# Transposing probabilities and rounded gelu values by DMA in halves of 2048 columns in place of TensorE

### What does this kernel compute?

```python
xn = layernorm(x)                                   # x: 4 x 4096 x 1024
q, k, v = xn @ Wq.T + bq, xn @ Wk.T + bk, xn @ Wv.T + bv
q, k = rope(q), rope(k)
attn = softmax(q @ k.T / sqrt(512)) @ v
h = qlinear(layernorm(xn) * gamma + beta, w1, b1)   # 1024 -> 4096
ffn = qlinear(gelu(h), w2, b2)                      # 4096 -> 1024
out = x + attn + ffn
# qlinear: rows rounded to 8-bit steps by their largest magnitude,
# weights rounded to -1, 0, 1 by their mean magnitude
```

### What was edited?

SP issues two transposing DMAs for each tile, of 2048 columns each, from `pr` to a new tile `pt`. In the feed-forward tiles VectorE takes off the rounding constant ahead of that (`centre`). The transposes on TensorE and the copies on ScalarE are gone, and so is their pair of PSUM banks, which the front gets: it has four banks, and runs three chunks ahead of the second product. SP's loads of weights are put between the transposing DMAs, and the DMA scratch is set to 8192.

```diff
-    nc = bass.Bass("TRN2", target_bir_lowering=False, detect_race_conditions=False)
+    nc = bass.Bass("TRN2", target_bir_lowering=False, detect_race_conditions=False,
+                   dynamic_dma_scratch_size=8192)
...
-            ptb = [sb(es_b, f"ptb{i}", [128, 512], BF16) for i in range(2)]
+            pt = sb(es_b, "pt", [128, 4096], BF16)
...
-            FB, TB, OB, VB = pb[0:2], pb[2:4], pb[4:6], pb[6:8]
+            FB, OB, VB = pb[0:4], pb[4:6], pb[6:8]
...
# SP
+                    def transpose(t, h):
+                        if t < 16:
+                            e.wait_ge(p_ex, 8 * t + 4 * h + 4)
+                        else:
+                            e.wait_ge(p_ce, 8 * (t - 16) + 4 * h + 4)
+                        if t:
+                            e.wait_ge(p_pv, 8 * (t - 1) + 4 * h + 4)
+                        e.dma_start_transpose(
+                            out=pt[:, h * 2048:(h + 1) * 2048].rearrange("p (s q) -> p s q", s=16),
+                            in_=pr[:, h * 2048:(h + 1) * 2048]).then_inc(p_tr[h], 16)
...
+                    for u in range(11):
+                        stage(u)
+                    for i in range(32):
+                        if i == 16:
+                            for c in range(7):
+                                e.wait_ge(p_pv, 8 * 15 + c + 1)
+                                e.dma_start(out=w2s[c], in_=w2q_d[c]).then_inc(p_w2[c], 16)
+                        transpose(i, 0)
+                        if i == 16:
+                            e.wait_ge(p_pv, 8 * 15 + 8)
+                            e.dma_start(out=w2s[7], in_=w2q_d[7]).then_inc(p_w2[7], 16)
+                        transpose(i, 1)
+                        if i:
+                            follow(i - 1, 7)
+                        for c in range(7):
+                            follow(i, c)
...
# TensorE
                     def second(t, c):
-                        k = 8 * t + c
-                        e.wait_ge(p_tev, k + 1)
+                        e.wait_ge(p_tr[c // 4], 16 * (t + 1))
...
-                        for c in range(1, 8):
-                            if c >= 2 and i + 1 < 32:
-                                front(i + 1, c)
-                            if i >= 0:
-                                transposes(i, c)
-                                second(i, c - 1)
-                        if i >= 0:
-                            second(i, 7)
+                        for c in range(8):
+                            if i >= 0:
+                                second(i, c)
+                            if c + 3 < 8 and i + 1 < 32:
+                                front(i + 1, c + 3)
...
# VectorE
+                    def centre(t, c):
+                        e.wait_ge(p_qz, 8 * (t - 16) + c + 1)
+                        e.tensor_scalar(out=pr[:, c * 512:(c + 1) * 512], in0=prh[:, c * 512:(c + 1) * 512],
+                                        scalar1=-MAGIC, scalar2=None, op0=ALU.add).then_inc(p_ce, 1)
...
                                 e.scalar_tensor_tensor(out=xr[j % 2][:, h * 512:(h + 1) * 512], in0=OB[h][:],
                                                        scalar=stc(SC2 + t % 2), in1=xr[j % 2][:, h * 512:(h + 1) * 512],
                                                        op0=ALU.mult, op1=ALU.add).then_inc(p_od, 1)
+                        if i >= 16:
+                            centre(i, 0)
+                            centre(i, 1)
                         for c in range(8):
...
                                 hidden_evict(i + 1, c)
                                 if c:
                                     hidden_max(i + 1, c - 1)
+                            if i >= 16 and c < 3:
+                                centre(i, 2 * c + 2)
+                                centre(i, 2 * c + 3)
...
# ScalarE
                     def quant(t, c):
                         e.wait_ge(p_sx, t - 15)
-                        if c == 0:
-                            e.wait_ge(p_tr, 8 * t)
+                        e.wait_ge(p_tr[c // 4], 16 * t)
...
-                    def evict(t, c):
...
```

More of the change, by code:

```diff
@@ L487, in build_nc @@
             p_sx = sem("p_hidden_scale_made")
-            p_p = sem("p_probs_made")
-            p_tr = sem("p_transposed")
-            p_tev = sem("p_transposes_evicted")
+            p_ex = sem("p_probs_made")
+            p_qz = sem("p_hidden_rounded")
+            p_ce = sem("p_hidden_centred")
+            p_tr = [sem(f"p_half_transposed{i}") for i in range(2)]
             p_pv = sem("p_second_chunk_done")
@@ L527, in stage, with spill @@
                         e.dma_start(out=wst[u % 3], in_=src).then_inc(p_ws[u % 3], 16)
[L529 to L533, removed]
+                    def spill(k):
                         e.wait_ge(p_wq, k + 1)
                         e.dma_start(out=wdst(k), in_=wof[k % 2]).then_inc(p_sp[k % 2], 16)
-                    e.wait_ge(p_sp[0], 16 * 32)
@@ new lines, in follow @@
+                    def follow(i, c):
+                        for k in abs_chunks(i, c):
+                            stage(8 + k + 3)
+                        k = quant_chunk(i, c)
+                        if k is not None:
+                            if k + 3 < 64:
+                                stage(72 + k + 3)
+                            spill(k)
+                    for u in range(11):
[14 more added lines that the diff above has]
+                            follow(i, c)
+                        if i == 14:
+                            e.wait_ge(p_sp[0], 16 * 32)
+                            e.wait_ge(p_sp[1], 16 * 32)
+                            for c in range(8):
+                                e.wait_ge(p_f, 8 * 15 + c + 1)
+                                e.dma_start(out=w1s[c], in_=w1q_d[c]).then_inc(p_w1[c], 16)
+                                if c == 0:
+                                    e.dma_start(out=stg[:], in_=d["b1_bc"]).then_inc(p_b1, 16)
@@ L600, in front @@
                         k = 8 * t + c
-                        if k >= 2:
-                            e.wait_ge(p_fev, k - 1)
+                        if k >= 4:
+                            e.wait_ge(p_fev, k - 3)
                         if c == 0 and t >= 2:
@@ L607, in front @@
                         for j in range(8):
-                            mm = e.matmul(FB[k % 2][:], tin[t % 2][:, j * 128:(j + 1) * 128],
+                            mm = e.matmul(FB[k % 4][:], tin[t % 2][:, j * 128:(j + 1) * 128],
                                           (big0[:, c * 4096 + j * 512:c * 4096 + (j + 1) * 512] if t < 16
@@ L612, in front @@
                         mm.then_inc(p_f, 1)
-                    def transposes(t, c):
-                        k = 8 * t + c
[L616 to L625, removed]
                     def second(t, c):
-                        k = 8 * t + c
-                        e.wait_ge(p_tev, k + 1)
+                        e.wait_ge(p_tr[c // 4], 16 * (t + 1))
                         if c == 0 and 1 <= t <= 16:
@@ L637, in second @@
                             for h in range(2):
-                                mm = e.matmul(OB[h][:], ptb[k % 2][:, s * 128:(s + 1) * 128],
+                                mm = e.matmul(OB[h][:], pt[:, c * 512 + s * 128:c * 512 + (s + 1) * 128],
                                               (big1[:, c * 4096 + s * 1024 + h * 512:c * 4096 + s * 1024 + (h + 1) * 512]
@@ L671, in _ @@
                             e.matmul(VB[0][:, 0:2], onesf[:], stc(TOT, 2), start=True, stop=True).then_inc(p_bc, 1)
+                        if i + 1 < 32:
+                            front(i + 1, 1)
                         if 1 <= i <= 16:
                             out_transposes(i - 1)
-                        if i >= 0:
-                            transposes(i, 0)
                         if i + 1 < 32:
-                            front(i + 1, 1)
+                            front(i + 1, 2)
                         if 1 <= i <= 16:
@@ L700, in score_evict @@
                         if t:
-                            e.wait_ge(p_p, k - 7)
+                            e.wait_ge(p_ex, k - 7)
                         if c == 0 and t:
                             e.wait_ge(p_sm, nm)
-                        e.tensor_scalar(out=fb[:, c * 512:(c + 1) * 512], in0=FB[k % 2][:], scalar1=1.0, scalar2=-3.0e38,
+                        e.tensor_scalar(out=fb[:, c * 512:(c + 1) * 512], in0=FB[k % 4][:], scalar1=1.0, scalar2=-3.0e38,
                                         op0=ALU.mult, op1=ALU.max, accum_out=mx8[:, c:c + 1]).then_inc(p_fev, 1)
@@ L718, in hidden_evict @@
                         e.wait_ge(p_f, k + 1)
-                        e.wait_ge(p_p, k - 7)
+                        if t == 16:
+                            e.wait_ge(p_ex, k - 7)
+                        else:
+                            e.wait_ge(p_qz, k - 135)
                         if t == 16 and c == 0:
@@ L722, in hidden_evict @@
```

(49 more changed lines are left out.)

### What did one profiled run look like?

How to read it: one execution, slowest core, us unless ns; L and a number is a source line. 1 busy time by engine, 2 the same in 40 slices (tenths; PEclk the granted TensorE clock), 3 DMA queues, 4 the chain that set the end, 5 groups by cost and what they waited for, 6 DMA issues and landing times.

```text
span 1503.7 us, 21121 instructions; the slowest of 8 cores (1360.2 to 1503.7 us)
## 1 busy us (share of the span) xinstructions
PE 1399.4 (93%) x6658; PEld 641.0 (43%) x6658; DVE 720.3 (48%) x1348; ACT 611.4 (41%) x1017; POOL 179.8 (12%) x162
## 2 busy tenths in 40 slices
PE   0469998999999999999999999999999999999995
PEld 0234443444444444444444444444444444444442
DVE  3898866313343356666666623333333343333331
ACT  2446654033444432322332226444444454444443
POOL 2535300221011101101111100000000000000000
PEclk9999999878888888888888888888888888888887
DMA  9335554426666665555555463211111111111101
GB/s 286 123 105 171 167 164 137 158 80 183 187 205 185 214 178 149 170 166 155 160 172 167 138 187 105 77 36 35 36 36 42 35 56 44 36 36 36 36 29 43
DMA packets 66684, 177.61 MB, mean 118 GB/s; under 512 B 7440, under 2 KB 23824, under 8 KB 66448
## 3 DMA queue, kind: packets, MB, share of 16 engines
q1 hardware_dynamic: 54384, 132.74, 29.9%
q0 software_dynamic: 12192, 43.52, 9.1%
HBM read 142.68 MB, written 33.55 MB: 117 GB/s over the span
## 4 chain that ended last, share of the span: by engine, by line
PE 78%; DMA 1%; ACT 1%; issue 1%; DVE 0%; DVEq 0%; POOL 0%; ACTq 0%; SPq 0%; POOLq 0%
PE pb L608 34%; PE pb L638 34%; PE pb L659 4%; PE pb L623 4%; DMA stg<-w_c 1%; PE pb L650 1%; ACT pr L856 0%; ACT stg L897 0%; ACT ptb L884 0%; DVE wsum L760 0%; ACT ob L866 0%; ACT pr L873 0%; DVE fb L704 0%; DVE xr L843 0%; DVE mx L732 0%
## 5 line engine op out<-in xcount | busy, mean ns | idle before, releaser
L608 PE MATMUL pb<-big,tin 128*128 128x512 bf16 (+1 forms) x2048 | 572.3, 431 | 1.2 <-PEq L166 1.2
L638 PE MATMUL pb<-big,ptb 128*128 128x512 bf16 (+1 forms) x2048 | 567.7, 431 | 1.6 <-ACT ptb L884 1.6
L608 PEld LDWEIGHTS pb<-big,tin 128*128 128x128 bf16 x2048 | 219.4, 108 | 300.7 <-issue 278.1
L638 PEld LDWEIGHTS pb<-big,ptb 128*128 128x128 bf16 x2048 | 211.0, 108 | 242.4 <-issue 222.3
L723 DVE SCALAR_TENSOR_TENSOR fb<-pb,st,stg 128x512 f32<-128x512 f32 x128 | 96.1, 751 | 329.9 <-PE pb L608 329.3
L882 ACT COPY ptb<-pb 128x512 bf16<-128x512 bf16 x128 | 74.8, 584 | 372.9 <-PE pb L623 372.9
L884 ACT ACTIVATE ptb<-pb,st 128x512 bf16<-128x512 f16 x128 | 87.9, 686 | 271.0 <-PE pb L623 270.9
L704 DVE TENSOR_SCALAR_CACHE_REDUCE fb<-pb 128x512 f32<-128x512 f32 x128 | 88.4, 690 | 227.0 <-PE pb L608 224.4
L248 PE MATMUL pb<-xnT,wk 128*128 128x512 bf16 x512 | 120.7, 386 | 2.0 <-ACT xnT L397 2.0
L873 ACT ACTIVATE pr<-fb,st 128x512 f16<-128x512 f32 x128 | 98.3, 802 | 27.8 <-DVE st L745 27.8
L856 ACT ACTIVATE pr<-fb,st 128x512 bf16<-128x512 f32 x128 | 91.7, 717 | 7.6 <-DVE st L712 7.5
(11 more groups left out here) (80 smaller groups left out, 979.7 us busy)
## 6 DMA issues: line engine op xcount, KB each, us to landing
stg<-w_c SPq DMA_DIRECT2D x128, 512.0 KB, 4.8
x<-x_keys SPq DMA_DIRECT2D x32, 512.0 KB, 4.2
tab<-rope_c SPq DMA_DIRECT2D x32, 256.0 KB, 4.5
xr<-x_keys POOLq DMA_DIRECT2D x16, 512.0 KB, 4.6
partial<-xr POOLq DMA_DIRECT2D x16, 512.0 KB, 3.7
xr<-partial POOLq DMA_DIRECT2D x16, 512.0 KB, 5.9
out<-xr POOLq DMA_DIRECT2D x16, 512.0 KB, 3.5
big<-wk_c SPq DMA_DIRECT2D x8, 512.0 KB, 16.7
```

The source lines that it names most:

```text
L608: mm = e.matmul(FB[k % 2][:], tin[t % 2][:, j * 128:(j + 1) * 128], (big0[:, c * 4096 + j * 512:c * 4096 + (j + 1) * 512] if t < 16 else w ...
L638: mm = e.matmul(OB[h][:], ptb[k % 2][:, s * 128:(s + 1) * 128], (big1[:, c * 4096 + s * 1024 + h * 512:c * 4096 + s * 1024 + (h + 1) * 512 ...
```

### How long did it take before?

| | us |
|---|---|
| time, median of 3 (1357.28 to 1365.05) | 1359.78 |
| profiled execution, span of its slowest core (core 1, clock 0.856) | 1503.7 |
| the same execution, span of core 6 (clock 0.964) | 1360.2 |
| median span of cores 0 to 3 and of cores 4 to 7 | 1494.6 and 1363.1 |
| TensorE busy on core 6, 900 to 1300 us, of 400 | 400.0 |
| VectorE and ScalarE busy there | 176.1 and 208.7 |

### What was expected?

TensorE was taken to bound both stages. From 1360 us, minus 28 kept in attention, plus 46 for late feed-forward transfers and 5 in the last tile, came about 1383 us, range 1335 to 1440.

### What happened to the run time?

New time over old: 1.0699, so slower.

The kernel became slower: 1454.49 us median against 1362.41 us of the kernel before, ratio 1.0699 (95% interval 1.0649 to 1.0748). The profiled execution's slowest core, core 0, spans 1450.5 us at a mean clock of 0.947; the rows of before are from core 6, 1360.2 us. The two spans differ by 90.3 us, as the times do by 92.

What follows compares the result with a forecast made beforehand.

Steps and rivals of the forecast that it cites:

- a loss of 23 us: Whole kernel: the forecast of about 1383 us set against 1360 us before, from 1360 - 28 + 46 + 5.
- the 0.22 us of transposes in each chunk: Both stages: four TensorE transposes removed from each of 256 chunks, saving 56 us in all, 28 us per stage.
- the chain: Feed-forward tile: VectorE's output, four centring passes and one eviction, with signalling about 3.9 us after the last second product.
- The cover: Feed-forward tile: three first products, 5.2 us, run during the 3.9 us before the transfer, so only 1.3 us of it hides.
- The last tile: End of feed-forward stage: some 5 us more lost, as no first products of a next tile cover the transfer.
- the transfer, put at 6 us: Feed-forward stage: a transposed 512 KB transfer estimated above plain ones (2.9 to 5.0 us), costing 3 us in 15 tiles, 46 us.
- its 28 us: Attention stage: 28 us gain kept, as about 8.7 us of matmuls between second products hide a transfer of 6 to 8 us.
- The rival named in the prediction: Feed-forward stage: transposed half lands in 2.9 us, stage stays level, kernel ends at about 1335 us; one chance in four.

### Why was the prediction wrong?

The forecast was 1383 us with 1440 us as its upper bound; 1454.49 us was measured. The direction and the main mechanism were right; one term was too small, one was missing, and one gain did not come. The sum had a loss of 23 us where the two profiled cores differ by 90.3. Some 47 of the 67 us between lie in the feed-forward stage, 26 in the attention stage.

The main cause of the slowdown is the late transfer in the feed-forward stage. A tile there cannot begin its second product before the first transposed half has landed, and that half lands too late: TensorE waits 5.7 us in most tiles for it, and then runs some of its products at half its clock, which costs about 2.3 us a tile more. A tile took 35.8 us in place of 29.4, 88.8 us in 14 tiles. With the feed-forward transfers left out and all else kept, a tile took 27.6 us and the kernel 1339.53 us, under the kernel before (ratio 0.9838, 0.9754 to 0.9923).

Right: that the 0.22 us of transposes in each chunk come off. The bare tile fell from 29.4 to 27.6 us, 8 times 0.22. Right, too, was the chain: VectorE's output, two centring passes, one eviction, two more passes, then the transfer, with three first products as cover. The cover was put at 1.3 us; it was 1.7 to 2.0 us (7.2 to 7.5 us of transfer and 0.2 us until TensorE starts, less 5.7 us of waiting), as the chain took about 3.4 us and not 3.9, a centring pass 0.24 us and not 0.3. The last tile had 8 us in the sum, 3 as every tile and 5 for the missing cover; it lost 5.2 (34.8 to 40.0 us), though its first half took 9.5 us to land and not 6, so the pieces of this term were not borne out.

Mis-sized: the transfer, put at 6 us as an estimate above the plain ones. Without company it takes 4.3 us, beside GpSimd's store and load of 512 KB each 7.2 to 7.6 us in most tiles. So the wait, 6 - 1.3 = 4.7 us in the forecast, was 5.9 us on the mean. The forecast took the transfer as one number and did not ask what else starts in that microsecond. The output step that opens the chain also releases the store, and the load stands right behind the store in GpSimd's order; both start 0.6 to 1.1 us ahead of the transfer. With both held back until the halves had landed, the transfer took 4.3 us, the wait fell to 2.6 us, the tile to 30.9 us, and the kernel to 1397.22 us (ratio 1.0226, 1.0101 to 1.0352, against 1.0699).

Missing: the clock. The sum charged a wait with its own length and nothing more. After a wait of 5.7 us the next products ran at 0.43 us a matmul in place of 0.216, and the granted clock over these tiles was 0.91. Filling the wait with 24 useless matmuls a tile brought the clock to 1.00, the 14 tiles from 500.6 to 472.5 us and the kernel to 1420.75 us (ratio 1.0435, 1.0349 to 1.0522): 28 us that the forecast did not have. A tile adds up as 27.6 of products, 5.9 of waiting (the list of waits has 82.0 us for these 14) and the remaining 2.3 of slow clock: 35.8 us.

Wrong: that attention keeps its 28 us because a transfer of 6 to 8 us hides there. It lands in 4.3 us as a rule there, and from the second tile on no second product waited for it, so the reason given held. But the stage got only 1.7 us shorter (615.3 to 613.6 us between the row maxima of tiles 0 and 17): TensorE was busy 46.0 us less, part of it at a higher clock (0.96 against 0.94), and idle 44.3 us more. The forecast looked at the second product's wait for the transfer, and not at what the transfer holds up. The first tile has nothing ahead of it, and TensorE waited 13.5 us there. In the other tiles TensorE waited for ScalarE's eviction of the attention output, 50.2 us against 12.7 before. That eviction comes late in part because SP issues in order: stores of quantized weights stand behind the two transfers, VectorE stands still for those stores (43.1 us, against 0.2 before) and evicts the scores late, and so ScalarE makes its exponentials, and the eviction behind them, late. Leaving the attention transfers out made the stage 47.0 us shorter and the kernel 1416.34 us (ratio 1.0422, 1.0341 to 1.0503). Issuing one tile's last store and load ahead of the next transfers took VectorE's waits to 15.3 us and TensorE's for the eviction to 33.8, and brought the feed-forward stage some 10 us forward or more, too little to be told from the times alone (ratio 1.0664, 1.0582 to 1.0746). Only moving that eviction ahead of the last four exponentials brought nothing (ratio 1.0803, 1.0649 to 1.0958; 46.3 us of waiting), so its place was not the cause. Of the 47.0 us without the transfers, 12.5 are the first tile's wait, 22.3 the waits for the eviction, and 15.6 TensorE's busy time at a clock of 0.99 in place of 0.96; 3.4 us of other idle time came back. How the waits for the eviction divide between SP's order and the busier DMA engines (a share of 0.77 against 0.61 before), and why the clock rose, stays open.

The rival named in the prediction, a transposed half that lands like a plain store in 2.9 us, did not come about. The Trainium skill, Advanced Engine Details and Errata, section X-Bar Transpose (TRN2), calls such transfers as fast as regular ones. Here 512 KB transposed took 4.2 us at best in the changed kernel, against medians of 3.2 us for the plain store of the output and 4.2 and 5.8 us for two groups of plain loads of that size: slower than the store that the rival names, not slower than those loads. By the time they keep the DMA engines, 5.6 to 6.4 us a MB against 3.1, the transposed ones do differ from what the Trainium skill says, and the measurement decides.

### What carries over to other kernels?

When work moves from an engine to a transfer, ask what else is issued in the same microsecond: here the step that released the transfer released a store too, and the length to put in the sum was that of the transfer in company, 7.2 us and more in place of 4.3. Charge a wait of TensorE with its own length and with the slow products behind it, and read the second part from a stretch of the trace that has such a wait: behind waits of 5.7 us it was about 2.3 us a tile here, behind waits of 2.6 us about 0.6. A queue that issues in order makes every later transfer wait for the condition of the new one, so look also for who waits for what stands behind it.

### What did the runs show of the hardware?

The transposing transfers move in very small packets. The profile's page counts 66,684 packets before and 199,794 after, 133,110 more for 64 transfers; the bytes of their queue grew from 132.74 to 166.30 MB, so a packet holds some 250 bytes.

They also keep the DMA engines longer for their bytes. In the 14 feed-forward tiles the share of 0.14 over 411.8 us at 45 GB/s is 57.7 us of all 16 engines for 18.5 MB; the share of 0.30 over 500.6 us at 66 GB/s is 150.2 us for 33.0 MB. The 14.5 MB that the transfers add cost 92.5 us, about 6.4 us a MB, against 3.1 us for the plain ones. With the store and the load held back the same sum (0.32 over 431.9 us, 76 GB/s) gives about 5.6 us a MB. These are differences of rounded shares, so estimates.

SP itself is held: issuing one took 1.7 to 2 us as a rule in attention tiles, and 4.7 to 5.3 us for the first half in feed-forward tiles, beside the store and the load; with these held back it took 1.7 to 2 us there too.
